# Moving the stores and the loads of x ahead of the shifted planes in the DMA queue

## The diff under test

In each period the block of stores and loads moves from the end of SyncE's program to the place between the base plane's copies and the shifted planes. Which transfers there are, and on which semaphores they wait, stays as it is.

```diff
@@ def period(p, p % 2) of the sync engine
                 if live(p + 1):
                     plane0(p + 1, 1 - pp)
+                if live(p - 3):
+                    for im in ORDER:
+                        store(p - 3, im)
+                        if live(p + 2):
+                            load(p + 2, im)
+                if live(p + 1):
                     column_shifts(p + 1, 1 - pp, 1)
                     row_shifts(p + 1, 1 - pp, 1)
                     upper(p + 1, 1 - pp, 1)
                     row_shifts(p + 1, 1 - pp, 2)
                     column_shifts(p + 1, 1 - pp, 2)
-                if live(p - 3):
-                    for im in ORDER:
-                        store(p - 3, im)
-                        if live(p + 2):
-                            load(p + 2, im)
```

## What the kernel has to compute

```python
out = binary_activation(x + bias0)                    # the sign
out1 = conv3x3(out, binarize_weight(w0))
out2 = conv3x3(shift4(out, 1), binarize_weight(w1))
out3 = conv3x3(shift4(out, 3), binarize_weight(w2))
bn = batch_norm(out1 + out2 + out3)
x1 = prelu(bn + x + bias1) + bias2
...
wav = concat(haar_dwt(x1))                            # four bands of 28 x 28
fused = relu(bn_eval(conv1x1(wav, fusion_w, fusion_b)))
spatial_out = sigmoid(conv7x7(mean_and_max_over_channels(fused))) * fused
channel_out = sigmoid(mlp(avg(spatial_out)) + mlp(max(spatial_out))) * spatial_out
projected = relu(bn_eval(conv1x1(channel_out, proj_w, proj_b)))
return haar_idwt(projected) + x1
```

## Baseline

| | |
|---|---|
| time, median of 3 runs | 698.48 us (694.25 to 699.09) |
| profiled execution, its own time | 700.67 us |
| its span | 698.9 us |
| mean granted TensorE clock | 0.866 of full speed |
| TensorE (PE) busy | 494.3 us, 71% |
| VectorE (DVE) busy | 489.8 us, 70% |
| ScalarE (ACT) busy | 336.3 us, 48% |
| GpSimd (POOL) busy | 232.0 us, 33% |
| DMA queue q1, share of 16 engines' span | 63.7%, 94.53 MB |
| SyncE waiting for the pack | 133.6 us in 15 waits |
| SyncE waiting for the wrapped copy | 56.8 us in 14 waits |

### Its profile

One profiled execution on the slowest core, in us unless ns is written; L12 is line 12 of the kernel. 1 busy time (PEld: TensorE's weight loads), 2 busy tenths in 40 slices (PEclk: granted clock), 3 DMA queues, 4 the chain that ended last, 5 costly groups with the idle time before them and its releaser, 6 DMA issues.

```text
span 698.9 us, 11554 instructions
## 1 busy us (share of the span) xinstructions
PE 494.3 (71%) x4688; PEld 240.8 (34%) x4688; DVE 489.8 (70%) x472; ACT 336.3 (48%) x502; POOL 232.0 (33%) x108
## 2 busy tenths in 40 slices
PE   0372879797779685868878786877778686794740
PEld 0231344344334342423434342433334242442310
DVE  2360656798879695867759887877759785888744
ACT  5231446655545545535555555545455553553430
POOL 2000000427262514425251524426251423535682
PEclk9885889999989998987979899989979998998755
DMA  8988853626859575675849576675948477561334
GB/s 229 170 178 142 166 105 52 107 43 110 213 99 215 92 171 137 117 188 91 220 75 212 114 143 172 101 200 93 220 75 210 106 134 185 77 165 48 89 72 116
DMA packets 82598, 95.28 MB, mean 136 GB/s; under 512 B 66438, under 2 KB 66830, under 8 KB 82544
## 3 DMA queue, kind: packets, MB, share of 16 engines
q1 hardware_dynamic: 82544, 94.53, 63.7%
HBM read 27.98 MB, written 25.69 MB: 77 GB/s over the span
## 4 chain that ended last, share of the span: by engine, by line
SPq 33%; DMA 25%; PE 16%; ACT 10%; issue 8%; DVE 5%; POOL 3%; POOLq 0%; ACTq 0%; DVEq 0%
DMA xin<-in_x 15%; SPq L263 9%; SPq L272 9%; PE cv L749 9%; SPq L241 8%; DMA planes<-planes 7%; SPq L284 4%; ACT wrap L394 3%; PE lb L825 3%; DVE res L677 2%; DMA planes<-pk 2%; ACT band L402 2%; POOL half L356 2%; ACT spt L418 2%; PE lb L791 1%
## 5 line engine op out<-in xcount | busy, mean ns | idle before, releaser
L749 PE MATMUL cv<-planes,wl 128*64 128x392 f16 x2304 | 266.4, 370 | 54.3 <-DMA planes<-pk 35.8
L364 POOL TENSOR_TENSOR res<-res,xin 128x1568 f32<-128x1568 f32 x30 | 106.8, 3560 | 305.1 <-DVE res L677 305.1
L749 PEld LDWEIGHTS cv<-planes,wl 128*64 128x64 f16 x2304 | 130.1, 119 | 180.9 <-issue 80.7
L479 ACT ACTIVATE qb<-cv 128x392 f16<-128x392 f32 x192 | 93.2, 491 | 178.2 <-PE cv L749 178.2
L624 DVE SCALAR_TENSOR_TENSOR xin<-cv,scale,xin 128x392 f32<-128x392 f32 x192 | 117.5, 619 | 78.7 <-PE cv L757 77.7
L356 POOL TENSOR_TENSOR half<-band 128x784 f32<-128x784 f32 x64 | 121.2, 1923 | 148.3 <-ACT band L402 148.3
L825 PE MATMUL lb<-spa,wps 64*64 64x392 f32 x512 | 69.0, 618 | 75.8 <-ACT band L402 57.7
L633 DVE SCALAR_TENSOR_TENSOR xin<-qb,bscale,xin 128x1568 f32<-128x1568 f16 x48 | 106.5, 2219 | 0.0
L383 ACT ACTIVATE sgn<-xin,pr 128x1568 f16<-128x1568 f32 x32 | 51.2, 1601 | 82.1 <-DMA xin<-in_x 76.8
L677 DVE SCALAR_TENSOR_TENSOR res<-half,obias 128x784 f32<-128x784 f32 x64 | 70.2, 1143 | 11.1 <-POOL half L356 11.1
L662 DVE TENSOR_TENSOR spt<-spt,sig 98x1024 f32<-98x1024 f32 x16 | 41.7, 2608 | 41.3 <-ACT sig L436 41.3
(11 more groups left out here) (76 smaller groups left out, 278.8 us busy)
## 6 DMA issues: line engine op xcount, KB each, us to landing
xin<-in_x SPq DMA_DIRECT2D x64, 392.0 KB, 7.4
out<-res SPq DMA_DIRECT2D x64, 392.0 KB, 4.8
planes<-pk SPq DMA_DIRECT2D x64, 210.0 KB, 3.7
planes<-planes SPq DMA_DIRECT2D x32, 420.0 KB, 4.1
planes<-wrap SPq DMA_DIRECT2D x128, 49.0 KB, 3.1
planes<-planes SPq DMA_DIRECT2D x32, 103.1 KB, 2.8
planes<-planes SPq DMA_DIRECT2D x32, 99.4 KB, 3.8
xin<-in_wnat SPq DMA_DIRECT2D x1, 864.0 KB, 9.7
```

Of the source, the lines that this page charges most:

```text
L364: nc.gpsimd.tensor_tensor(res[:, im, :], res[:, im, :], xin[:, l % SLOTS, im, :], ALU.add).then_inc(s_out, 1)
L479: nc.scalar.activation(qb[:, n, :], cv[:, n % RING, 0:TN], ACT.Copy, scale=STEP / PACK).then_inc(s_q, 1)
L749: one = nc.tensor.matmul(cv[f * C:(f + 1) * C, bank, 0:TN].rearrange("p (r w) -> p r w", w=W), wl[:, v, k, :], pl[:, row:row + TR, col:col ...
```

## Expected

A loop through the DMA queue, with loads of x issued last, was taken to bound the period. Gaining 4.5 us less 1.5, net 3 us in eleven periods plus a little clock, about 36 us, gave 662 us, range 640 to 695.

## On the chip

Change in run time: +2.2%.

With the block moved the kernel takes 712.90 us (median of 4 runs, 710.14 to 714.65), and the kernel before takes 698.79 us beside it (4 runs, 694.25 to 704.76). The ratio of after to before is 1.022, with a 95% interval of 1.016 to 1.029: slower by about 2%, and by some 14 us. A ratio leaves out the executions that are more than 1.5% above the fastest of the same kernel, so it can differ a little from the quotient of the two medians.

What follows compares the result with a forecast made beforehand.

Steps and rivals of the forecast that it cites:

- The loop through the loads of x: DMA queue: loads of x, issued last, land 8.79 us later; signs, pack and base plane copies follow, closing each 38.8 us period.
- the sign waits: ScalarE idle for x before both signs, 3.75 and 2.70 us; about 1.5 and all 2.70 us were to go.
- The issues ahead of the shifts: SyncE: four stores and four loads issue before the shifted planes, about 9 us, some 4.5 formerly waiting for the wrapped copy.
- The upper copy is issued at 20 us and lands at 24: First shifted plane's last copy, timed behind the base plane: uses up 6 us of slack, takes back about 1.5 us.
- TensorE's stall shortens: TensorE behind the sign waits: shorter stall and half-clock stretch after it, counted within the 4.5 us gained a period.
- plus a little from the clock: TensorE's clock: a small extra gain, given no size of its own, on top of net 3 us in eleven periods.
- On the other side: Shifts wait for bulk and share bandwidth; upper copy lands at 31 us, period grows 2 us, 720 us; slower by over 1%: 0.14.

## Review

### Why the prediction was wrong

The forecast was 662 us, in a range of 640 to 695, and the kernel took 712.9 us against 698.8 before.

**Main cause.** The stores and loads of a period take SyncE 9.6 us to issue. Ahead of the shifts, they moved the last copy of the first shifted plane (the upper copy) from 14.3 to 21.9 us behind the first copy of the base plane. TensorE is ready for the first tile on that plane (tile 4) at about 23 us, and could start it only at 26.0, in the mean. So it waited some 3 us in every period, its granted clock went to the lower level behind that wait, for most of the stretch, and the work from tile 4 to the end of tile 6 took 10.65 us instead of 7.87. These two terms, +2.46 and +2.78 us, outweigh the 4.24 us that the vanished waits for x give back: +1.0 us a period. That the time of issue suffices is shown by the kernel that has the block ahead but moves an eighth of its bytes: it took 657.9 us, and 715.6 us with eight further issues (6 us) that move next to nothing, while its shifts, once begun, took no longer than before. That the clock is what turns a gain into a loss is shown by the kernel that gave TensorE work in the stall: its periods with the clock at 1.00 lasted 36.9 to 37.7 us, below the 39.5 us of before, and those with the low clock 40.9 to 41.5 us; 3.0 us of that difference are the clock, the rest a longer wait.

Point by point:

- *The loop through the loads of x bounds the period, and the sign waits go.* Right. In the steady periods the signs wait for x no more, and from the end of tile 6 to the next base plane copy it takes 3.79 us instead of 8.03. The forecast was 4.5 us a period, and this stretch gave back 4.24. (A period before is 39.5 us in the mean; the 38.8 us of the forecast was a short one, which the sum does not use.)
- *The issues ahead of the shifts take about 9 us, 4.5 of them hidden in the wait for the wrapped copy.* Right: 9.6 us, and the first shift went out 5.5 us later in the mean, at 12.3 us instead of 6.8.
- *The upper copy is issued at 20 us and lands at 24, which takes back 1.5 us.* Mis-sized. It was issued at 21.9 us, and the tile that waits for it started at 25.9 (medians), because the shifts themselves also took 2.3 us longer from their first issue to the upper copy (9.7 instead of 7.4 in the mean), behind and beside the 3.2 MB of stores and loads. It took back 2.46 us.
- *TensorE's stall shortens, and with it the stretch at half clock; "plus a little from the clock".* This is the step that failed. The old stall, behind the late signs, did shrink, and the low stretch behind it too: up to tile 4 TensorE is busy for 18.1 us a period instead of 19.2. But the slack of the first shifted plane was used up, so a new stall came ahead of tile 4, and the sum had no term for what follows such a stall: 2.78 us a period for the same matmuls, most of them at half the clock. Taken together the clock cost some 1.5 us of TensorE's time a period, where the sum had a small gain: it stood there with the wrong sign.
- *On the other side: the upper copy lands at 31 us, the period grows by 2 us, 720 us.* The direction and nearly the time came true, but the plane was there at 25.9 us and not at 31, and the period grew by 1.0 us and not by 2. It needed much less delay than that, because the clock added its own 2.8 us; that the time came near 720 us is in that part luck.

With -4.24 + 2.46 + 2.78 = +1.0 us in eleven periods the sum gives 11 us, against the 14 us between the medians and the 9.5 us between the profiled spans.

In the change itself the upper copy went out 7.9 us later in the mean: 5.5 us had passed before the first shift was issued, and 2.3 came while the shifts were built. What stays open is how much of the first part is due to bytes as well, since a pair of loads with an eighth of the bytes is issued in 1.24 us instead of 3.06 to 3.39. With the stores and loads issued by GpSimd the copy went out at 19.2 us; with issues on SyncE and hardly any bytes at 21.8 us. So stores and loads that SyncE does not issue delay it by 4.9 us too, but only with the issues did TensorE stall in every period.

### What to carry to other kernels

Moving a block in an in-order issuing queue takes its issue time from everything behind it: before moving it, add up the issues (here eight of them, 9.6 us), take off what the queue waited for anyway at that place, and hold the rest against the slack of what comes behind. The same block, placed behind the transfers of the plane that is needed first, took 660 us instead of 713. And where a plane would come late to TensorE by a few microseconds, the stall need not be the whole price: look in the windows for the granted clock behind such stalls, and add the matmuls that will run at the lower one. Here a stall of 3.1 us was followed by 2.8 us of that kind.

### What the runs showed of the hardware that was not expected

- A pair of loads of x of 392 KB each, one for each half of the partitions, takes SyncE 3.06 to 3.39 us to issue, with an eighth of the bytes 1.24 us; a pair of stores of the same full size takes 1.24 us where it stands directly behind loads. Which property of the load makes it dear wasn't tried.
- Four column shifts are issued in 2.7 us on SyncE alone, but took 7.24 us while the stores and loads went out through GpSimd. Full DMA engines alone don't explain it: their share was about 1 in that stretch (1.01, at 312 GB/s), but also while the change issued its four in 2.73 us (1.05, at 347 GB/s). The cause wasn't tried.
- 24 small matmuls in a 3 us stall, 1.35 us of work, kept the clock at 1.00 in five periods of eleven, and were worth 19 us in total against the change.
